# Two-expert FFN in slots of two 128-row tiles, with the layer-1 bias folded into the weights and GELU applied twice

## The diff under test

- A tile is 128 rows instead of 256, and a slot holds two tiles, which can belong to different pairs of experts. There are (256 + 28) / 2 = 142 slots instead of 156. The unroll goes from 6 to 4 slots, with two left at the end of the 36 rounds, and each slot's experts are read from the table for every slot instead of every three.
- Layer 1 is computed per tile: 48 matmuls of 128 columns instead of 24 of 256. Layer 2 has the same 48 matmuls of 128 columns, in another order; it waits for the split of one expert at a time, and its bias matmuls come first and use 128 rows, of which all but two are zero, instead of 2 rows.
- The layer-1 bias is folded: a normalised token sums to zero over its channels, so channel 127 is taken out of the weights and its place in the row holds 1, which multiplies the bias. A matrix product with a fold matrix prepares the weights on TensorE, in the first image's turn, and ScalarE copies them out of PSUM.
- With no bias to add, ScalarE applies GELU to 1024 columns in one instruction, twice: once with fp32 output and once with fp16 output. VectorE no longer casts, it only subtracts.
- Empty rows are written by three queues, tile by tile of 128 rows; the table goes from SBUF to SBUF by one transfer instead of through DRAM; the rows of a slot come in two transfers; expert_out has four buffers instead of three.

```diff
-TILE = 256
-HALVES = TILE // P
+TILE = P
+HALVES = 2
 REGION = TOKENS + 2 * TILE
 EMPTY_ROW = NP // 2 * REGION
 ROWS = EMPTY_ROW + TILE
-SLOTS = TOKENS // TILE + NP
-UNROLL = 6
-OUT_SLOTS = 3
+SLOTS = (TOKENS // TILE + NP) // HALVES
+UNROLL = 4
 OUT_BUFS = 4
-ROUNDS = SLOTS // UNROLL
-GROUP = 3
-WINDOW = GROUP + 1
-GROUPS = UNROLL // GROUP
-COLS = GROUPS * WINDOW
-ENTRY = GROUPS + UNROLL
-assert SLOTS % UNROLL == 0 and UNROLL % OUT_SLOTS == 0 and ROUNDS <= P and ROWS < 2 ** 24
+ROUNDS = -(-SLOTS // UNROLL)
+TAIL = SLOTS - (ROUNDS - 1) * UNROLL
+WINDOW = 2 * HALVES
+COLS = HALVES * (UNROLL + 1)
+ENTRY = UNROLL + UNROLL * HALVES
+assert TOKENS // TILE + NP == SLOTS * HALVES and 0 < TAIL < UNROLL and ROUNDS <= P and ROWS < 2 ** 24
...
+        "fold": np.where(p[None, :] == P - 1, 0.0, np.eye(P) - (p[:, None] == P - 1)),
+        "biasrow": np.kron(np.eye(P)[:, 0:E], (p == P - 1)[None, :] * WSCALE),
...
+        def hidden(m, n, c):
+            return banks[:, 2 * m + n, c * P:(c + 1) * P]
+
+        def hidden_all(m):
+            return banks[:, 2 * m:2 * m + 2, :].rearrange("p b n -> p (b n)")
...
-            sp.dma_start(table_dram, table_cols[0:ROUNDS, :]).then_inc(table_stored, 16)
-            sp.wait_ge(table_stored, 16)
-            sp.dma_start(table[:], table_dram.rearrange("r v -> (r v)").rearrange("(a n) -> a n", a=1)).then_inc(table_in, 16)
+            sp.dma_start(table[:].rearrange("a (r v) -> a r v", v=ENTRY), table_cols[0:ROUNDS, :]).then_inc(table_in, 16)
+            write_pads(sp, range(0, NP, 3)[PADS_BEFORE:], pads_written)
...
+            def slot_rows(i, s):
+                if not (isinstance(i, int) and i == 0):
+                    sp.wait_ge(returned[s], i * (HALVES * 16))
+                for n in range(HALVES):
+                    start = sp.value_load(table[0:1, bass.ds(i * ENTRY + (UNROLL + HALVES * s + n), 1)],
+                                          min_val=0, max_val=ROWS - TILE)
+                    sp.dma_start(row_in[s][:, n, :], rows_dram[bass.ds(start, TILE), :]).then_inc(row_loaded[s], 16)
...
+            def fold_weights():
 
                 pe.wait_ge(w_in, 2 * FC * 16)
-                pe.wait_ge(prep_dve, 7)
+                pe.wait_ge(prep_dve, 8)
+                pe.wait_ge(gate_ready, 4)
                 for e in range(E):
-                    for c in range(FC):
-                        n = e * FC + c
-                        mm = pe.matmul(banks[:, 7, n:n + 1], w1f[:, c, e, :], gb_t[:, E + e:E + e + 1],
-                                       start=True, stop=True)
-                mm.then_inc(prep_pe, 1)
+                    wait(pe, prep_act, e - 1)
+                    o = z[:, e % 2, :].rearrange("p (c h) -> p c h", c=FC)
+                    pe.matmul(o, fold_w[:, e * P:(e + 1) * P], w1f[:, :, e, :], start=True, stop=False)
+                    pe.matmul(z[:, e % 2, :], bias_row[:, e * P:(e + 1) * P], stage_b1, start=False, stop=True).then_inc(prep_pe, 1)
...
             def layer1(i, s, offsets):
                 r = s % 2
                 pe.wait_ge(xl_ready, upto(i, s, more=1))
-                for m, off in enumerate(offsets):
+                for m in range(2):
                     wait(pe, gelu_ready, upto(i, s, 2, m - 1))
-                    for c in range(FC):
-                        o = hidden(m, c)
-                        hi, lo = w1h[c][:, bass.ds(off, P)], w1l[c][:, bass.ds(off, P)]
-                        pe.matmul(o, hi, xh[r], start=True, stop=False)
-                        pe.matmul(o, hi, xl[r], start=False, stop=False)
-                        mm = pe.matmul(o, lo, xh[r], start=False, stop=True)
+                    for n in range(HALVES):
+                        off = offsets[n][m]
+                        xhn, xln = (a[r][:, n * P:(n + 1) * P] for a in (xh, xl))
+                        for c in range(FC):
+                            o = hidden(m, n, c)
+                            hi, lo = w1h[c][:, bass.ds(off, P)], w1l[c][:, bass.ds(off, P)]
+                            pe.matmul(o, hi, xhn, start=True, stop=False)
+                            pe.matmul(o, hi, xln, start=False, stop=False)
+                            mm = pe.matmul(o, lo, xhn, start=False, stop=True)
                     mm.then_inc(h_ready, 1)
 
             def layer2(i, s, offsets):
                 r = s % 2
-
-                pe.wait_ge(split_lo, upto(i, s, 2, 2))
-                for m, off in enumerate(offsets):
-
-
-                    for c in range(FC):
-                        a, b = ([part[r][m][:, c * TILE + n * P:c * TILE + (n + 1) * P] for n in range(HALVES)]
-                                for part in (hh, hl))
-                        hi, lo = w2h[c][:, bass.ds(off, C)], w2l[c][:, bass.ds(off, C)]
-                        for n in range(HALVES):
-                            pe.matmul(result(s, n, m), a[n], hi, start=m == c == n == 0, stop=False, skip_group_check=True)
-                            pe.matmul(result(s, n, m), b[n], hi, start=False, stop=False, skip_group_check=True)
-                        for n in range(HALVES):
-                            pe.matmul(result(s, n, m), a[n], lo, start=False, stop=False, skip_group_check=True)
-                    bias = b2hl[:, bass.ds(off, C)]
+                for m in range(2):
+                    pe.wait_ge(split_lo, upto(i, s, 2, m + 1))
                     for n in range(HALVES):
-                        mm = pe.matmul(result(s, n, m), ones_hl[:], bias, start=False, stop=True, skip_group_check=True)
+                        off = offsets[n][m]
+                        o = result(s, n, m)
+                        pe.matmul(o, ones_hl[:], b2hl[:, bass.ds(off, C)], start=m == n == 0, stop=False,
+                                  skip_group_check=True)
+                        for c in range(FC):
+                            a, b = (part[r][m][:, (n * FC + c) * P:(n * FC + c + 1) * P] for part in (hh, hl))
+                            hi, lo = w2h[c][:, bass.ds(off, C)], w2l[c][:, bass.ds(off, C)]
+                            pe.matmul(o, a, hi, start=False, stop=False, skip_group_check=True)
+                            pe.matmul(o, b, hi, start=False, stop=False, skip_group_check=True)
+                            mm = pe.matmul(o, a, lo, start=False, stop=c == FC - 1, skip_group_check=True)
                     mm.then_inc(y_ready, 1)
 
-            def experts_of(i, group):
-
-                packed = pe.value_load(table[0:1, bass.ds(i * ENTRY + group, 1)])
-                return [[pe.snap((packed >> (6 * n + shift)) & ((E - 1) * P), min_val=0, max_val=(E - 1) * P)
-                         for shift in (3, 0)] for n in range(WINDOW)]
-
-            def round_of_tiles(i, first=False, last=False):
-
-                for s in range(UNROLL):
-                    if s % GROUP == 0:
-                        before, *group = experts_of(i, s // GROUP)
-                    if not (last and s == UNROLL - 1):
+            def experts_of(i, s):
+                packed = pe.value_load(table[0:1, bass.ds(i * ENTRY + s, 1)])
+                pairs = [[pe.snap((packed >> (6 * k + shift)) & ((E - 1) * P), min_val=0, max_val=(E - 1) * P)
+                          for shift in (3, 0)] for k in range(WINDOW)]
+                return pairs[:HALVES], pairs[HALVES:]
+
+            def round_of_tiles(i, slots=UNROLL, first=False, last=False):
+                for s in range(slots):
+                    before, now = experts_of(i, s)
+                    if not (last and s == slots - 1):
                         turn_tile(i, s + 1)
-                    layer1(i, s, group[s % GROUP])
+                    layer1(i, s, now)
                     if not (first and s == 0):
                         layer2(i, s - 1, before)
-                    before = group[s % GROUP]
                 if last:
-                    layer2(i, UNROLL - 1, before)
+                    layer2(i, slots - 1, now)
 
...
-                act.wait_ge(prep_dve, 8)
-                act.wait_ge(prep_pe, 2)
                 for e in range(E):
-                    nc.scalar.activation(w1f[:, :, e, :], w1f[:, :, e, :], ACT.Copy, scale=gb_t[:, e:e + 1])
+                    act.wait_ge(prep_pe, e + 2)
+                    nc.scalar.activation(w1f[:, :, e, :], z[:, e % 2, :].rearrange("p (c h) -> p c h", c=FC), ACT.Copy)
                     nc.scalar.activation(w2f[:, :, e, :], w2f[:, :, e, :], ACT.Copy, scale=WSCALE).then_inc(prep_act, 1)
...
-                    a = nc.scalar.activation(rows[q][:, b, 0:C], ln[q][:, b, :], ACT.Identity, bias=shift2[q][:, b:b + 1],
+                    a = nc.scalar.activation(rows[q][:, b, 0:C - 1], ln[q][:, b, 0:C - 1], ACT.Identity, bias=shift2[q][:, b:b + 1],
...
-            def gelu(i, s, experts):
+                nc.scalar.activation(xh[s % 2], banks[:, 6 + s % 2, 0:HALVES * P], ACT.Copy).then_inc(xh_ready, 1)
+
+            def gelu(i, s):
                 for m in range(2):
```

(127 more changed lines are left out.)

75 lines of the change are left out of this document (32 added, 43 removed).

## The program it belongs to

```python
x = x + _L0_conv_ref(_ln_c(x), w1, b1, w2, b2)      # gate from the channel mean, per pixel
t = _to_tokens(x)                                   # 32768 x 128
t = t + _L0_ffn_ref(_ln_t(t), Wr, br, ln_g, ln_b, W1, b1, W2, b2)

# inside _L0_ffn_ref, E = 8, H = 512
weights, top_idx = top 2 of softmax(xt @ Wr + br), renormalised
xn  = (xt - mean) * rsqrt(var + 1e-5)
xe  = xn * ln_g[e] + ln_b[e]
h   = gelu(xe @ W1[e] + b1[e], approximate=False)   # 128 -> 512
y   = h @ W2[e] + b2[e]                             # 512 -> 128
out = sum over the two experts of weight * y
```

## Baseline

| | before |
|---|---|
| time, median of 3 | 1673.3 us (1672.89 to 1673.69) |
| span of the profiled execution | 1669.9 us |
| TensorE (PE) busy | 1380.2 us, 83% of the span |
| TensorE weight loads (PEld) busy | 1154.4 us, 69% |
| VectorE (DVE) busy | 1243.4 us, 74% |
| ScalarE (ACT) busy | 937.2 us, 56% |
| GpSimd (POOL) busy | 631.3 us, 38% |
| chain that ended last, by engine | PE 70%, DVE 12%, issue 5%, ACT 5%, DMA 5% |

### One profiled run, no edit

The page is one execution under the profiler, slowest core; times in us unless marked ns, Lnnn a source line. Parts: engine busy times, 40 slices in busy tenths (PEclk is TensorE's granted clock), DMA queues, the critical chain, the costliest instruction groups (busy, mean ns, idle before and its releaser), DMA issues.

```text
span 1669.9 us, 50819 instructions
## 1 busy us (share of the span) xinstructions
PE 1380.2 (83%) x13963; PEld 1154.4 (69%) x13964; DVE 1243.4 (74%) x3713; ACT 937.2 (56%) x2479; POOL 631.3 (38%) x644
## 2 busy tenths in 40 slices
PE   4636667666765189999999999999999999999655
PEld 3435445444443178888888888888888888888544
DVE  5798999999898367777777777777777777777443
ACT  1925555555554056666666666666666666666333
POOL 0275555555555323333333333333333333333200
PEclk9656666656656589999999999999999999999855
DMA  5222332233222511111111111111111111110399
GB/s 162 78 66 89 111 114 97 97 111 106 101 98 77 117 44 44 40 40 41 43 41 41 41 40 41 43 41 41 43 40 39 41 41 41 40 27 21 111 358 337
DMA packets 125087, 131.22 MB, mean 79 GB/s; under 512 B 16014, under 2 KB 104391, under 8 KB 125053
## 3 DMA queue, kind: packets, MB, share of 16 engines
q1 hardware_dynamic: 90141, 73.79, 15.3%
q0 software_dynamic: 18176, 34.14, 6.4%
q10 hardware_dynamic: 16736, 22.87, 4.1%
HBM read 59.16 MB, written 58.45 MB: 70 GB/s over the span
## 4 chain that ended last, share of the span: by engine, by line
PE 70%; DVE 12%; issue 5%; ACT 5%; DMA 5%; SPq 1%; DVEq 1%; POOL 0%; ACTq 0%; POOLq 0%
PE banks L548 9%; PE banks L531 8%; PE banks L551 8%; PE banks L549 8%; PE banks L533 8%; PE banks L532 8%; PE banks L486 4%; PE banks L554 4%; DMA arena<-expert_out 4%; PE banks L520 3%; PE banks L504 3%; DVE arena L753 2%; ACT arena L648 2%; PE banks L590 1%; PE banks L477 1%
## 5 line engine op out<-in xcount | busy, mean ns | idle before, releaser
L1155 POOL DMA_INDIRECT expert_out<-arena x312 | 337.2, 1081 | 662.0 <-DVE arena L756 610.6
L699 ACT ACTIVATE arena<-banks,b1p 128x256 f32<-128x256 f32 x1248 | 471.9, 489 | 143.1 <-PE banks L533 142.5
L548 PE MATMUL banks<-w2h,arena 128*128 x2496 | 414.4, 220 | 1.7 <-DVE arena L753 1.7
L549 PE MATMUL banks<-w2h,arena 128*128 x2496 | 412.7, 219 | 0.0
L753 DVE TENSOR_TENSOR arena<-arena 128x1024 f16<-128x1024 f32 (+2 forms) x352 | 396.5, 1126 | 11.9
L1076 DVE CAST arena<-arena 128x1024 f16<-128x1024 f32 x312 | 215.4, 690 | 243.8 <-ACT arena L699 243.8
L1134 POOL DMA_INDIRECT sorted_rows<-arena,pos x256 | 261.8, 1023 | 264.7 <-DVE arena L981 133.8
L551 PE MATMUL banks<-w2l,arena 128*128 x2496 | 343.1, 219 | 0.0
L531 PE MATMUL banks<-arena,w1h 128*128 128x256 f16 x1248 | 341.5, 274 | 0.8 <-ACT arena L699 0.6
L532 PE MATMUL banks<-arena,w1h 128*128 128x256 f16 x1248 | 341.3, 273 | 0.0
L533 PE MATMUL banks<-arena,w1l 128*128 128x256 f16 x1248 | 341.3, 273 | 0.0
(11 more groups left out here) (131 smaller groups left out, 1857.3 us busy)
## 6 DMA issues: line engine op xcount, KB each, us to landing
arena<-sorted_rows SPq DMA_DIRECT2D x156, 132.0 KB, 2.2
arena<-in_x SPq DMA_DIRECT2D x32, 512.0 KB
residual<-arena SPq DMA_DIRECT2D x32, 512.0 KB, 3.0
arena<-expert_out SPq DMA_DIRECT2D x32, 512.0 KB, 8.2
out<-arena ACTq DMA_DIRECT2D x32, 512.0 KB, 6.2
expert_out<-arena POOLq DMA_INDIRECT x312
residual<-in_L_ffn_W ACTq DMA_DIRECT2D x8, 512.0 KB, 9.2
sorted_rows<-arena,pos POOLq DMA_INDIRECT x256
```

Source lines behind the costliest of these rows:

```text
L548: pe.matmul(result(s, n, m), a[n], hi, start=m == c == n == 0, stop=False, skip_group_check=True)
L549: pe.matmul(result(s, n, m), b[n], hi, start=False, stop=False, skip_group_check=True)
L699: a = nc.scalar.activation(h32[m][:, c * TILE:(c + 1) * TILE], hidden(m, c), ACT.Gelu, bias=b1p[c][:, bass.ds(e, 1)], scale=1.0 / WSCALE)
L1155: pool.indirect_dma_start(tokens_dram[:, :], bass.IndirectOffsetOnAxis(ap=row_in[s][:, n, TOKEN:TOKEN + 1].bitcast(U32), axis=0), expert_o ...
```

## On the chip

Change in run time: +30.6%.

The changed kernel takes 2182.9 us (median of 4 runs, 2181.26 to 2184.09) beside 1673.1 us for the kernel before: a ratio of 1.306, 95% interval 1.304 to 1.308. It is slower by 510 us, where 122 us less had been forecast.

The account below looks back on a forecast made before the run. The prediction took TensorE, busy throughout the FFN stage, as the bound: 1673 - 135 (fewer, shorter slots) + 8 (folding weights) - 5 (pads, table) + 10 (reading experts) = 1551 us, range 1525 to 1600 us.

Parts of the forecast that it names:

- TensorE's column time as the bound: FFN stage: TensorE busy 279.99 of 280 us at full clock, while VectorE and ScalarE have room.
- Fewer slots at the same pace: FFN stage: 142 slots instead of 156 at the old 6.20 us each, 87 us less.
- the gap around the 2-row bias matmuls: Layer 2: if changing to a 2-row operand and back costs this, 128 rows save 0.4 us a slot, 57 us in all.
- the 10 us for reading the experts: FFN stage: reading experts for every slot may cost 0.1 us a slot, some 10 us.
- three times the register work: Layer 1, in the rival: TensorE's sequencer must feed 48 more instructions with three times the register work.
- its strongest rival: FFN stage: TensorE's sequencer can't feed layer 1 in time; 6.9 us a slot, kernel 1689 us; slower given 0.05.
- At most 5.1 us a slot: FFN stage: ScalarE's four GELUs, weighting and copying make at most 5.1 us a slot, below the slot time.
- VectorE's cast was off the path: FFN stage: the cast VectorE loses was off the path and gives nothing back.
- Folding the weights: +8 us: Weight preparation: sixteen fp32 matmuls at 1.06 us, about 17 us alternating with ScalarE, where ScalarE alone takes 10; some 8 more.
- the pads and the table: Pads over three queues and the table's shorter way return about 5 us.

## Review

### Why the prediction was wrong

The main cause of the measured outcome: with experts of its own for each of the two tiles, a slot puts 75 register instructions and 8 fused ones (multiply and add in one) into TensorE's instruction stream, for the addresses of the weights, instead of about 36 and 3. They take about 0.10 us each, so that the stream needs 10.3 us a slot where the matmuls, which stream one column after the other, need 5.8. Shown by three kernels that differ only in how TensorE gets its experts. With six row buffers the changed kernel takes 2175.5 us with all of these instructions, 1556.5 us with half of them (the second tile on the first one's experts), and 1545.9 us with none (experts as constants).

- **What bounds the stage.** The prediction took TensorE's column time as the bound and went on to count columns. That holds for the kernel before, in whose FFN stage PE is busy 279.99 of 280 us. It doesn't hold after: PE is busy 265.20 of 300 us, and ScalarE and VectorE are busy for only 141 and 99 us of them.
- **Fewer slots at the same pace, and the gap around the 2-row bias matmuls: -135 us.** This mechanism held. The changed kernel with constant experts and six row buffers has slots of 5.81 us (5.86 were forecast), and its FFN stage takes 831 us beside 979 before, 148 us less. That this kernel's 1545.9 us lie 5 us from the 1551 forecast for the change is in part luck: the slots gave back 13 us more than forecast, the work ahead of the stage took 18 us more, and the 10 us for reading the experts are not in it. The 0.21 us on each side of the pair of 2-row bias matmuls stay when the kernel before gets its experts from constants, so register work doesn't make them. In the 128-row form they are gone: its matmuls start 0.055 us from their neighbours. No run changed this form alone. The Trainium skill (TensorEngine Tiling (Array Packing), Key Properties) says that changing the tiling mode drains TensorE. The 0.1 us that each side costs over the usual 0.11 us would fit that, but no run here shows that a 2-row matmul is such a change.
- **The price of the instruction stream: the step that failed.** The sum had 0.1 us a slot for reading the experts for every slot, and no row stood behind that figure. Measured, with six row buffers in both kernels, was 2175.5 - 1545.9 = 629.6 us, 4.4 us in each of 142 slots. The number of instructions was not the slip: the prediction spoke of three times the register work, and it is twice. What it had wrong is their price, about 0.10 us each, and that they can hide only while the stream's time stays below that of the columns. In the kernel before the price couldn't be read, since they passed behind 6.2 us of streaming columns: taking them all out of it moved 1673.4 to 1670.1 us, no more than that kernel varies by itself. The prediction did name this as its strongest rival, with 0.05 for slower and a slot of 6.9 us, and put it down to the greater number of matmuls as much as to registers; that was still 494 us short. The matmuls proved harmless: the kernel before with layer 1 in 48 short matmuls took 1680.9 us.
- **The ring.** The prediction didn't look at the buffers. Four row buffers instead of six are a limit at about 8.8 us a slot: from a slot's last result to the transposes that reuse its buffer 11.2 us pass, and every second slot TensorE stands for some 4 us (17 waits, 70.1 us in 300). The limit lies under the 10.36 us of the change and so costs it almost nothing (2175.5 us with six buffers, 2182.9 with four), but with experts from constants it takes 398 us (1943.9 against 1545.9).
- **ScalarE.** At most 5.1 us a slot was right: in the kernel with slots of 5.81 us it is busy for 241.65 of 300 us, 4.7 us a slot, and TensorE never waits for it. That VectorE's cast was off the path fits the trace (VectorE is busy for 99 of 300 us after), but no run put the cast back.
- **Folding the weights: +8 us, its matmuls sized at half.** Sixteen fp32 matmuls of 512 columns were to take 17 us. Each shows as two records in the trace, and the mean of one record was taken for the price of one matmul. The timeline of the kernel after:

```profile
52.58 2.06 PE L468 MATMUL banks<-residual 128*128 128x512 f32 x2
54.56 2.07 PE L469 MATMUL banks<-residual 8*128 8x512 f32 x2
56.56 2.08 PE L468 MATMUL banks<-residual 128*128 128x512 f32 x2
```

Each of the sixteen takes 2.0 us, 32 us in all (52.58 to 84.61), not 17. ScalarE, which was to take 10 us alone, waits 2.89 us for each expert but the first. With the pads and the table, the FFN stage starts 20 us later; that it was to start about 3 us later was the forecast. How much of the 20 the pads gave back was not tried by itself.

What stays open: how the time at the head of a slot divides. There the table load, the address of the table's entry, the values that the waits are compared with and the waits themselves come together, and the steps to and from the transposes have medians of 0.59 and 0.50 us. Nor was it tried how many instructions just hide: with 37 and 4 a slot takes 5.88 us, 0.07 above none.

### What to carry to other kernels

Where weight addresses come from registers, count the instructions between the matmuls in the compiled stream before counting columns, and price them: at about 0.10 us each here they were free while their sum stayed below the time of the columns, and set the pace above it. 36 of them to 78 matmuls and 37 to 102 were all but free; 75 to 102 made the slot 1.77 times as long (10.27 against 5.81 us). Order the loops, or choose what shares an expert, so that one address serves several matmuls. An engine that is busy all the time hides other limits close below: ask of each ring of buffers how long its round trip is (11.2 us here) and whether the new pace still covers it, and see whether an operation shows as more than one record before taking its mean as the price.

### What the hardware showed that was not expected

- Register instructions in TensorE's stream take about 0.10 us each where the stream is behind: steps of 0.11, 0.21, 0.31 and 0.40 us over one to four of them. Where the stream is ahead the same instructions leave no gap (0.06 us from start to start with half of them and six row buffers).
- The cost of instruction issue has a knee. With six row buffers, 37 against 0 register instructions a slot made 10.7 us in the whole kernel, 75 against 37 made 619 us. A stretch with few such instructions lets the stream get ahead, and the lead carries over later ones: in the kernel whose second tile shares the experts of the first the gaps of 0.11 us showed behind the loop's branch, and were gone later in the loop. The Trainium skill (TensorE: Matmul & The Clock Gate, Architectural detail: the array is 16× 32×32, not 1× 128×128) states a queue 64 deep for TensorE. The lead that the trace shows agrees with a deep queue; its depth can't be read from these runs.
- A stall costs more than its length. In the changed kernel with experts from constants and its four row buffers, TensorE stood 3.89 us, worked 1.1 us at full clock and then at half of it, 1.2 GHz, for the rest of layer 1. The timeline, with starts 0.055 us apart at first and 0.11 later:

```profile
1103.39 0.44 PE L525 MATMUL banks<-cst,arena 128*128 128x128 f32 x2 [3.89 <-DMA arena<-sorted_rows]
...
1104.06 0.22 PE L540 MATMUL banks<-arena,w1h 128*128 128x128 f16 x1
1104.12 0.22 PE L541 MATMUL banks<-arena,w1l 128*128 128x128 f16 x1
...
1106.41 0.31 PE L539 MATMUL banks<-arena,w1h 128*128 128x128 f16 x1
1106.52 0.31 PE L540 MATMUL banks<-arena,w1h 128*128 128x128 f16 x1
```

The windows view of the slow part, with the granted clock as the third number from the end:

```profile
1104.60:1107.80 3.20, 3.20 (x33) 3.20 (x31) 0.24 (x2) 1.94 (x2) 0.00 (x0) 0.50 0.15 42
```

From 1104.60 to 1107.91 layer 1 went at half clock, 3.3 us, of which about 1.6 were lost on top of the stall. With a stall of 70.1 / 17 = 4.1 us in every second slot, 5.81 + 2.1 + 0.8 = 8.7 us come close to the 8.8 us measured for a slot; this is an estimate from one stall. In the unmodified change the gaps in the stream are short and spread out, and the clock stayed at 0.99 to 1.00.
